# Attention and experts on one core: masks, splits, stack transfers and score banks moved in a hand-ordered pipeline

### What is the reference?

```python
x = layernorm(x + attention(x, w_qkv, w_out))     # x: 8 x 256 x 128, 16 heads of 8, window of 128, softmax
x = layernorm(x + moe(x))                         # 8 experts, top 2 of a softmax over x @ router_w
# moe: y = gelu(x @ w_in[e] + b_in[e]) @ w_out[e] + b_out[e], times the token's probability of expert e
```

### What does the change do?

- **Split.** For batches 0 to 5 POOL does what `split_x1` did, in `share_x1`, at offset 32. Batches 6 and 7 stay on DVE. `first_layer` of a chunk waits for `x1_lo_done` of its batches.
- **POOL's order.** In a slot, `mask_probs` stands ahead of `first_deviation`.
- **`take_low`** on DVE moves from offset -13 to -12, behind that slot's maxima.
- **Transfers.** `stack(b)` moves from offset -11 to -8. It then stands behind `stack_max(b-2)` in SP's list, in the same slot. Single loads of columns, rows and weights move by one or three slots, to stand behind it too.
- **Two pairs of banks.** From pair 54 of 64 (slot 65, `FIRST_TWICE`) every even pair goes to score banks 0 and 1, the odd ones to `st`; a pair waits for the exponential of the pair before the last. The banks of the experts' layers are reassigned to fit.
- **Idle matmuls.** `keep_warm(2)` at the end of each of PE's slots 65 to 72, into score bank 2.

```diff
+FIRST_TWICE = LAST_S1 + 2 - S2 + (LAST_S1 - S2) % 2
...
-        hid_bank = [score_bank[0][:, :], score_bank[1][:, :]]
-        y_bank = [score_bank[2][:, :], st[:, 0, :], st[:, 1, :], o_bank[:, :]]
+        hid_bank = [score_bank[2], score_bank[0]]
+        y_bank = [score_bank[1], st[:, 0, :], st[:, 1, :], o_bank[:, :]]
...
+        def pair_banks(n):
+            return score_banks[:, 0:2, :] if n >= FIRST_TWICE and n % 2 == 0 else st
...
-                b = batch_at(slot, PROJECT_QK + 3)
-                if b is not None:
+                b = batch_at(slot, STACK)          # -8
+                if b is not None and b > 1:
                     stack(b)
-                if slot == 9:
+                if slot == 10:
...
-                if slot in (14, 30, 46, 54):
-                    load_rows((14, 30, 46, 54).index(slot))
-                if slot == 38:
+                if slot in (17, 33, 49, 57):
+                    load_rows((17, 33, 49, 57).index(slot))
+                if slot == 41:
...
+            def share_x1(b):
+                cols = slice(b * T, (b + 1) * T)
+                pool.wait_ge(x1_copied, b + 1)
+                pool.tensor_copy(x1_hi[:, cols], x1_t[:, :]).then_inc(x1_hi_done, 1)
+                pool.wait_ge(x1_hi_done, b + 1)
+                pool.tensor_tensor(x1_lo[:, cols], x1_t[:, :], x1_hi[:, cols].bitcast(F32), ALU.subtract).then_inc(x1_lo_done, 1)
...
             for slot in range(LAST_S2 + 2):
-                b = batch_at(slot, PROJECT_OUT + 1)
-                if b is not None:
-                    first_deviation(b)
                 n = quad_at(slot + PV - S2 - 2)
                 if n is not None:
                     mask_probs(*n)
+                b = batch_at(slot, PROJECT_OUT + 1)
+                if b is not None:
+                    first_deviation(b)
+                b = batch_at(slot, TURN_X1 + 2)
+                if b is not None:
+                    share_x1(b)
...
-                b = batch_at(slot, PROJECT_QK + 1)
+                b = batch_at(slot, PROJECT_QK + 2)
                 if b is not None:
                     take_low(b)
-                b = batch_at(slot, TURN_X1 + 1)
-                if b is not None:
-                    split_x1(b)
...
-                if b or p:
-                    pe.wait_ge(exp_done, PAIRS * b + p)
+                n = PAIRS * b + p
+                if n == FIRST_TWICE:
+                    pe.wait_ge(maxima, B * JOBS)
+                elif n > FIRST_TWICE:
+                    pe.wait_ge(exp_done, n - 1)
+                elif n:
+                    pe.wait_ge(exp_done, n)
+                to = pair_banks(n)
...
+                else:
+                    pe.wait_ge(logits_copied, b)          # turn_attention, batches 6 and 7
...
+                if e == 0:
+                    pe.wait_ge(x1_lo_done, 2 * c + 2)     # first_layer
+                if n == 1:
+                    pe.wait_ge(exp_done, B * PAIRS - 1)
...
+                if slot > LAST_S1 + 1 and slot < LAST_S2 - 1:
+                    keep_warm(2, hid_bank[0])
                 if slot == LAST_S2 - 1:
                     pe.wait_ge(w_lo_done, 1)
-                    pe.wait_ge(maxima, B * JOBS)
                     first_layer(0, 0)
```

More of the change, by code:

```diff
@@ L44 @@
 COPY_O, TURN_O, TURN_ATTN, PROJECT_OUT, TURN_X1, LOGITS = 22, 23, 25, 26, 30, 31
-PROJECT_QK = -14
+PROJECT_QK, STACK = -14, -8
 LAST_S1, LAST_S2 = 8 * B - 1, 8 * B - 1 + S2
@@ L87, in sem @@
             return ctx.enter_context(nc.semaphore(name))
-        score_bank = [ctx.enter_context(nc.psum_tensor(f"score_bank{i}", [P, 512], F32)) for i in range(3)]
+        score_banks = ctx.enter_context(nc.psum_tensor("score_banks", [P, 3, 512], F32))
+        score_bank = [score_banks[:, i, :] for i in range(3)]
         st = ctx.enter_context(nc.psum_tensor("st", [P, 2, 512], F32))
@@ L445, in _ @@
             for slot in range(LAST_S2 + 2):
+                n = quad_at(slot + PV - S2 - 2)
+                if n is not None:
+                    mask_probs(*n)
                 b = batch_at(slot, PROJECT_OUT + 1)
@@ L448, in _ @@
                     first_deviation(b)
-                n = quad_at(slot + PV - S2 - 2)
-                if n is not None:
-                    mask_probs(*n)
+                b = batch_at(slot, TURN_X1 + 2)
+                if b is not None:
+                    share_x1(b)
             pool.wait_ge(gate_pad, 1)
@@ L479, in exponentials @@
                 nc.scalar.activation(probs[g][:, :, two, :].rearrange("p k j c -> p j k c"),
-                                     st[:, :, 0:3 * P].rearrange("p j (k c) -> p j k c", k=3), ACT.Exp, scale=SCALE).then_inc(exp_done, 1)
+                                     pair_banks(PAIRS * b + p)[:, :, 0:3 * P].rearrange("p j (k c) -> p j k c", k=3), ACT.Exp, scale=SCALE).then_inc(exp_done, 1)
             def take_top(b):
@@ L965, in _, with keep_warm @@
             mm = nc.tensor.matmul
-            def keep_warm(count):
+            def keep_warm(count, bank=o_bank[:, :]):
                 for _ in range(count):
-                    mm(o_bank[:, :], idle_rows[:, 0:P], idle_rows[:, :], start=True, stop=True)
+                    mm(bank, idle_rows[:, 0:P], idle_rows[:, :], start=True, stop=True)
             def project_qk(b):
@@ L1053, in turned_scores @@
                             at = kt * P + 64 * half
-                            last = mm(st[cols, r, kt * T:kt * P + T], k[rows, p, at:at + 64], q[rows, p, kt * P:T], start=b > 0 or kt == 0, stop=b > 0, skip_group_check=True)
+                            last = mm(to[cols, r, kt * T:kt * P + T], k[rows, p, at:at + 64], q[rows, p, kt * P:T], start=b > 0 or kt == 0, stop=b > 0, skip_group_check=True)
                 for kt in range(2):
@@ L1059, in turned_scores @@
                                 rows, cols = slice(64 * r, 64 * r + 64), slice(64 * half, 64 * half + 64)
-                                last = mm(st[cols, r, kt * T:kt * P + T], pick_max[rows, p, :], max_t[0][rows, kt * P:T], start=False, stop=True, skip_group_check=True)
+                                last = mm(to[cols, r, kt * T:kt * P + T], pick_max[rows, p, :], max_t[0][rows, kt * P:T], start=False, stop=True, skip_group_check=True)
                 last.then_inc(st_ready, 1)
@@ L1277, in _ @@
             unit(0, 4)
-            pe.wait_ge(logits_copied, B - 1)
             turn_attention(B - 1)
```

### What does the profiler show before the change?

The page is one execution under the profiler, slowest core; times in us unless marked ns, Lnnn a source line. Parts: engine busy times, 40 slices in busy tenths (PEclk is TensorE's granted clock), DMA queues, the critical chain, the costliest instruction groups (busy, mean ns, idle before and its releaser), DMA issues. The chain is left out here.

```text
span 208.1 us, 6162 instructions
## 1 busy us (share of the span) xinstructions
PE 176.3 (85%) x2444; PEld 124.7 (60%) x2444; DVE 158.6 (76%) x468; ACT 115.2 (55%) x216; POOL 84.2 (40%) x157
## 2 busy tenths in 40 slices
PE   7688977597989989897897876897999979999960
PEld 3354554364656556565565543554998969999960
DVE  7986958259598797795968899607589868998883
ACT  5442076367676766774746566435555396474630
POOL 7940036335383643763735648326012302313003
PEclk9999999969999999999979997559999999999998
DMA  4489495826357366588000000000000001001011
GB/s 141 146 242 241 120 245 170 182 84 149 96 165 161 101 166 147 154 163 202 0 6 5 2 8 0 0 3 0 0 5 0 0 0 54 0 27 28 0 52 50
DMA packets 23127, 17.25 MB, mean 83 GB/s; under 512 B 1827, under 2 KB 21179, under 8 KB 23099
## 3 DMA queue, kind: packets, MB, share of 16 engines
q1 hardware_dynamic: 23099, 16.87, 31.8%
HBM read 9.35 MB, written 7.34 MB: 80 GB/s over the span
## 5 line engine op out<-in xcount | busy, mean ns | idle before, releaser
L479 ACT ACTIVATE probs<-st 128x768 f32<-128x768 f32 x64 | 52.0, 812 | 34.5 <-PE st L1054 31.3
L436 POOL TENSOR_SCALAR_AFFINE_SELECT probs<-probs 128x1024 f32<-128x1024 f32 x32 | 35.0, 1094 | 47.4 <-ACT probs L479 47.4
L706 DVE TENSOR_REDUCE max_parts<-score_bank 128x2 f32<-128x384 f32 x64 | 32.6, 550 | 6.5 <-PE score_bank L1034 6.3
L1054 PE MATMUL st<-stack 51*64 51x256 bf16 (+3 forms) x512 | 24.5, 269 | 11.8 <-ACT probs L479 6.9
L587 ACT ACTIVATE hid<-score_bank,b_in_sb 128x512 f32<-128x512 f32 x32 | 22.0, 687 | 21.2 <-PE score_bank L1156 21.2
L1054 PEld LDWEIGHTS st<-stack 51*64 51x64 bf16 (+1 forms) x512 | 9.6, 109 | 26.9 <-ACT probs L479 13.9
L1076 PE MATMUL o_bank<-probs,v 128*32 128x256 f32 x256 | 22.3, 423 | 3.1 <-POOL probs L438 3.1
L709 DVE TENSOR_REDUCE max_parts<-score_bank 128x4 f32<-128x512 f32 x32 | 20.5, 683 | 4.9 <-PE score_bank L1034 4.8
L1023 PE MATMUL score_bank<-edges,ident_bf 64*64 64x256 bf16 (+1 forms) x192 | 20.1, 308 | 4.2 <-DVE max_parts L706 2.5
L438 POOL TENSOR_SCALAR_AFFINE_SELECT probs<-probs 128x512 f32<-128x512 f32 x32 | 20.8, 649 | 0.0
L853 DVE SCALAR_TENSOR_TENSOR x_rows<-st,gate,x_rows 128x128 f32<-128x128 f32 x64 | 18.1, 343 | 2.4 <-PE st L1170 2.0
(11 more groups left out here) (131 smaller groups left out, 337.4 us busy)
## 6 DMA issues: line engine op xcount, KB each, us to landing
stack<-scratch SPq DMA_DIRECT2D x28, 192.0 KB, 3.9
scratch<-parts SPq DMA_DIRECT2D x16, 192.0 KB, 2.5
scratch<-parts SPq DMA_DIRECT2D x24, 128.0 KB, 2.2
x_rows<-x SPq DMA_DIRECT2D x4, 256.0 KB, 5.4
out<-y_sb SPq DMA_DIRECT2D x8, 128.0 KB, 1.8
x_t_sb<-x_t SPq DMA_DIRECT2D x3, 256.0 KB, 3.5
w_in_sb<-w_in SPq DMA_DIRECT2D x1, 512.0 KB, 6.4
w_out_sb<-w_out SPq DMA_DIRECT2D x1, 512.0 KB, 5.0
```

The source lines that it names most:

```text
L436: pool.affine_select(out=own, in_=own, compare_op=ALU.is_ge, fill=0.0, base=0, pattern=[[0, 2], [0, 4], [1, P]], channel_multiplier=-1).th ...
L479: nc.scalar.activation(probs[g][:, :, two, :].rearrange("p k j c -> p j k c"), st[:, :, 0:3 * P].rearrange("p j (k c) -> p j k c", k=3), A ...
L706: nc.vector.tensor_reduce(top[:, 1, r, pair:pair + 2], bank[:, 0:384].rearrange("p (h c) -> p h c", h=2), X_AXIS, ALU.max, negate=True).th ...
L1054: last = mm(st[cols, r, kt * T:kt * P + T], k[rows, p, at:at + 64], q[rows, p, kt * P:T], start=b > 0 or kt == 0, stop=b > 0, skip_group_c ...
```

### How fast was the old version?

| | |
|---|---|
| median of 3 runs | 207.93 us (205.0 to 209.8) |
| profiled execution | 209.78 us, span of its instructions 208.1 us |
| mean granted TensorE clock | 0.946 |
| busy | PE 176.3 us (85%), DVE 158.6 (76%), ACT 115.2 (55%), POOL 84.2 (40%) |
| DMA | 17.25 MB, mean 83 GB/s, nearly all before 95 us |

### Did it help?

New time over old: 0.954, so faster.

| | before | after |
|---|---|---|
| median | 208.63 us (4 runs, 205.0 to 209.8) | 196.97 us (4 runs, 196.86 to 197.19) |
| ratio | | 0.954, 95% interval 0.943 to 0.966 |
| profiled execution | 209.78 us, span 208.1 us | 196.86 us, span 195.1 us |
| mean granted TensorE clock | 0.946 | 0.987 |
| busy | PE 176.3, DVE 158.6, ACT 115.2, POOL 84.2 us | PE 170.2, DVE 151.5, ACT 114.4, POOL 91.9 us |

The kernel is faster by 4.6%, and run again it gave 196.91 us (ratio 0.950, 0.946 to 0.954). Each ratio leaves out the runs of the kernel before that lie more than 1.5% above its fastest, so it need not be the ratio of the medians. The forecast was 197.0 us. The profiled execution lost 12.92 us where the sum had 12.9. That agreement to a few hundredths is luck: the profiled execution of before was the slowest of its four, and the experiments show that several terms were not where I put them.

The account below looks back on a forecast made before the run. PE bounds the kernel, held up by transfers of maxima, DVE and POOL order and the tail. Terms 2.4 + 1.0 + 0.7 + 1.1 + 1.1 + 0.5 + 6.1 = 12.9 us off 209.78 gave 197 us; range 192.5 to 203.5.

Parts of the forecast that it names:

- Every sign named ahead: No DMA wait before batches 1, 5; clock 1.00 from 105 us; mask behind last exponential; last product about 12 us earlier.
- The DMAs and their clock: Later transfers remove waits before batches 1 and 5, 2.4 and 1.1 us; lower clock behind them, 1.0 and 1.1 us.
- The latency argument: Batch 1's maxima, with nothing issued just before, take 3.0 us from copy to PE's start instead of 5.6.
- The split: Moved off DVE: 0.25 us for each of three batches, 0.7 us together, and another 0.7 us in the tail.
- The masks: Put ahead of `first_deviation` on POOL: 0.5 us of the 0.95 us wait at 114.35; 1.2 us at the last mask.
- PE soon meets DVE's maxima: Reason for taking only 0.5 us of the 0.95 us mask wait at 114.35.
- The tail: Slots 65 to 74 and after: 4.2 us if clock holds, 1.2 at last mask, 0.7 from the split; 6.1 us.
- `take_low`: Moved behind the slot's maxima on DVE: costed at nothing, same finish before the maximum PE waits for next.
- The tail at half clock: Rival: clock stays at 0.50 in the tail, slots 70 to 74 take 14.6 us; 203.4 us, chance 0.12.
- `stack_max` late: Rival: stack reads issued behind the maxima's DMAs delay them, batches 1 to 5 wait 2.4 us; 214 us, chance 0.05.
- no visible change: Rival: each split on POOL holds up a DVE instruction 1.2 us, six make 7 us; 204 to 208 us, chance 0.05.
- DVE becomes the bound: Rival: a third to half of the 12.9 us goes into new waits for maxima; 201 to 203 us, chance 0.18.

Follow-up runs that it names:

- warm_and_split: Kernel after with seven idle matmuls (ends of slots 69 and 72) instead of sixteen, and the split of x1 on DVE for every batch: 196.98 us.

### Why was the prediction right, and where its steps were not?

**The bound and the places: right.** Every sign named ahead came: no DMA wait before batches 1 and 5, clock 1.00 from 105 us, the mask straight behind the last exponential, the last value product 13.0 us earlier.

**The DMAs and their clock: right, shown.** 2.4 + 1.1 with 1.0 + 1.1 of clock made 5.6 us; putting them back costs 5.2. The latency argument held too: the copy ended at 35.69 us, and the weight load that waited 0.33 us for the transfer began at 38.78, 3.1 us later, without a gap on PE's own row. The sum counted no wait for batch 3, which came to 0.6 us in the kernel with the old slots, and the clock behind batch 5 lost nothing there.

**The split: too large.** The two terms of 0.7 us were worth -0.3 together. That is nothing, given the start. For the first the lower bound, 0, was right and not "of 0.7 I take 0.25": in the kernel after DVE waits for PE's scores where the split was. The second is real, but only in a kernel whose PE arrives earlier (warm_and_split). Of the 1.0 us gained over slots 22 to 43, 0.7 is that of the masks, 0.33 at each of slots 31 and 39.

**The masks: mis-sized most.** 0.5 ahead of the tail and 1.2 at the last mask are 1.7 us; the order is worth 3.6. I had taken up the waits of 0.95 and 1.13 us and passed over a third:

```profile
127.20 0.78 PE L1076 MATMUL o_bank<-probs,v 128*32 128x256 f32 x8 [1.06 <-POOL probs L438]
```

This row is from PE's timeline of the kernel before, right ahead of the half clock. Two steps failed. The reason "PE soon meets DVE's maxima" gave half of a wait away, but 0.75 us stays at slots 55 and 63 each. And I priced the order by the waits visible in before. At slot 54 none is visible there, since PE had lost 1.07 us to a DMA three slots earlier; once that goes, the late mask shows (0.95 us at 96.12 in the kernel with the old order).

**The tail: right in size, wrong in cause.** Slots 70 to 74 gave 4.1 us where the sum had 4.2, and the clock did hold. But the step that gave this to banks and idle matmuls failed: without both the kernel is 1.3 us faster, at full clock. In before, the wait of 1.06 us above stands right ahead of the half clock, and those for ScalarE (0.92) and for the last mask (1.13) come once it has fallen. With the DMA waits gone the dip is to 0.90 and 0.76, and with the waits for masks gone too there is none. That the masks are the other half is argued from the wait of 1.04 us, not isolated: split and `take_low` differ as well. Nor was it tried whether the idle matmuls matter with the masks behind: that kernel kept them, and its clock was 1.00.

Priced from the side of the kernel after (banks and idle matmuls as one), the edits make 5.2 + 3.6 - 0.3 - 0.2 - 1.3 = 7.0 us. The medians are 10.2 and 11.7 us apart in the two comparisons, by the ratios 9.5 to 10.3 us, and the two profiles 12.9. I put the rest down to the half clock of before's tail; that is argued, not shown. Its windows from 125 to 145 us show 0.76, 0.50, 0.50 and 0.88, or 2.4 + 5 + 5 + 1.2 = 13.6 us at the lower level, worth 6.0 us by the prediction's factor of 1.8, and 7.0 + 6.0 is about the 12.9 of the profiles. Taken out of the kernel after, no single edit brings it back whole: without the idle matmuls the windows of 0.91 and 0.75 make 3.4 us at the lower level, without any of the others there is none in the tail. The runs of before spread over some 8 us and those of each changed kernel over 2 at most, which fits a clock that falls in differing amounts; one profile of before can't show it.

**`take_low`: right at nothing, partly by luck.** The maxima and the low part don't simply change places: 0.28 us is lost before slot 11 and 0.44 gained at slot 22.

**The range.** Its low end was put at "4 us more in all"; the terms that it names make 3.4 (0.6 of clock, 1.4 of the split, 1.4 at the last mask).

**The rivals.** The tail at half clock, `stack_max` late and no visible change didn't come. Nor did "DVE becomes the bound": PE's waits for maxima are 3.4 us, with 3.3 before. As to the Trainium skill's page "SBUF — State Buffer", section "Who interferes with whom": no DVE instruction behind which PE waits was held up by the split on POOL. The two that read PSUM, the reciprocals and `attn`'s products, took 0.36 and 0.62 us beside it as without it, which agrees with its exemption for at most one SBUF input; `split_max`, with two SBUF inputs, took 0.13 us longer. Its blocking rule shows at full size elsewhere (below).

### What carries over to other kernels?

On an engine that works in order, put what is ready and waited for ahead of what must wait: two calls swapped gave 3.6 us, the reordered transfers 5.2, and the other four edits together nothing or less (the banks with the idle matmuls cost 1.3). Price each edit by taking it out of the new kernel and not by where the traces part, and expect that a clock term may belong to no single edit. Before adding idle work to hold a clock, remove the waits that make it fall, then look whether it still falls.

### What did the runs show of the hardware?

A DVE instruction with both inputs in SBUF and POOL's masks hold each other up. DVE's timeline of the kernel with seven idle matmuls, and POOL's of the same:

```profile
118.01 1.12 DVE L689 TENSOR_TENSOR route<-route,row_stat 128x64 f32<-128x64 f32 x1
...
120.40 0.22 DVE L686 TENSOR_TENSOR route<-route,row_stat 128x64 f32<-128x64 f32 x1
```

```profile
117.95 1.10 POOL L451 TENSOR_SCALAR_AFFINE_SELECT probs<-probs 128x1024 f32<-128x1024 f32 x1
```

An instruction of this size takes 0.22 us free and 1.12 us when it comes just behind the start of a mask of 1.10 us. The other way round, in the kernel after (POOL's mask, then DVE's remainder of the weights):

```profile
113.47 1.61 POOL L453 TENSOR_SCALAR_AFFINE_SELECT probs<-probs 128x512 f32<-128x512 f32 x1
```

```profile
112.59 2.01 DVE L797 TENSOR_TENSOR w_in_lo<-w_in_sb,w_in_hi 128x1024 fp32r<-128x1024 f32 x1
```

The mask takes 1.61 us where it otherwise takes 0.63, and ends 0.5 us after DVE's instruction does. The first case agrees with the same section of the Trainium skill: two SBUF inputs contend with a GpSimd instruction that reads SBUF, and the later one is blocked for the whole of the other.

The length of a single wait doesn't decide PE's clock. In the kernel with the transfers in their old slots the wait of 1.55 us at 40.75 is followed by a window of 0.66, and that of 1.66 us at 96.45 by windows that all show 1.00.
